# A new order of all engines' calls, and a compaction with the queries on the partitions, in a macaron block with relative attention

**Profiler page.** The page is one execution under the profiler, slowest core; times in us unless marked ns, Lnnn a source line. Parts: engine busy times, 40 slices in busy tenths (PEclk is TensorE's granted clock), DMA queues, the critical chain, the costliest instruction groups (busy, mean ns, idle before and its releaser), DMA issues.

```text
span 140.8 us, 6586 instructions; the slowest of 8 cores (136.8 to 140.8 us)
## 1 busy us (share of the span) xinstructions
PE 124.3 (88%) x3020; PEld 107.6 (76%) x3020; DVE 111.5 (79%) x163; ACT 91.6 (65%) x122; POOL 28.0 (20%) x47
## 2 busy tenths in 40 slices
PE   0079988889999999978999999999999999899773
PEld 0057955478999899867888998799889888787462
DVE  5387266965799999997969799999999999444822
ACT  3025916889869999897688569839957565911041
POOL 8439044203850000000000000260000016000220
DMA  4797952336993191370000000000000000000001
GB/s 106 130 268 139 313 159 60 88 88 129 219 247 84 45 172 18 84 140 9 5 5 5 5 0 5 5 5 0 5 5 23 7 5 5 5 19 5 0 0 37
DMA packets 20378, 9.31 MB, mean 66 GB/s; under 512 B 14208, under 2 KB 19840, under 8 KB 20224
## 3 DMA queue, kind: packets, MB, share of 16 engines
q1 hardware_dynamic: 20352, 8.91, 26.7%
HBM read 6.28 MB, written 2.62 MB: 63 GB/s over the span
## 4 chain that ended last, share of the span: by engine, by line
PE 78%; DVE 9%; ACT 5%; DMA 3%; issue 3%; POOL 1%; ACTq 0%; DVEq 0%; POOLq 0%
PE ps_s L437 14%; PE ps_s L430 11%; PE ps_x L479 7%; PE ps_x L501 6%; PE ps_x L451 5%; PE ps_x L459 5%; PE ps_s L566 4%; PE ps_s L442 4%; DMA weights<-x 3%; PE ps_s L479 3%; PE ps_x L575 3%; PE ps_x L553 2%; PE ps_x L528 2%; ACT weights L750 2%; PE ps_x L543 2%
## 5 line engine op out<-in xcount | busy, mean ns | idle before, releaser
L742 ACT COPY weights<-ps_s 128x1024 f32<-128x1024 f32 x32 | 31.8, 1020 | 10.3 <-PE ps_s L437 9.4
L1062 DVE TENSOR_TENSOR weights<-weights,mb 128x2048 f32<-128x2048 f32 (+1 forms) x17 | 36.8, 2174 | 0.0
L750 ACT ACTIVATE weights<-weights 128x2048 f32<-128x2048 f32 (+1 forms) x17 | 30.8, 1817 | 3.5 <-DVE weights L1062 3.5
L430 PE MATMUL ps_s<-qh,k 128*128 128x64 bf16 x512 | 25.6, 193 | 0.8 <-DVE k L315 0.5
L437 PE MATMUL ps_s<-qq,tr 128*128 128x32 bf16 x640 | 26.2, 194 | 0.0
L430 PEld LDWEIGHTS ps_s<-qh,k 128*128 128x128 bf16 x512 | 21.0, 98 | 3.7 <-issue 1.2
L437 PEld LDWEIGHTS ps_s<-qq,tr 128*128 128x128 bf16 x640 | 22.4, 100 | 0.0
L1038 DVE TENSOR_TENSOR mtmp<-weights 128x1024 f32<-128x1024 f32 x15 | 18.3, 1217 | 1.8 <-ACT weights L742 1.6
L1310 POOL TENSOR_TENSOR rstd<-var,minus_half 128x1 f32<-128x1 f32 x4 | 2.6, 654 | 82.1 <-DVE var L1086 82.1
L1053 DVE TENSOR_REDUCE top<-ps_x 128x4 f32<-128x512 f32 x16 | 10.9, 682 | 2.8 <-PE ps_x L451 2.8
L501 PE MATMUL ps_x<-weights,tv 128*32 128x64 f32 x640 | 12.0, 221 | 0.2 <-ACT weights L750 0.2
(11 more groups left out here) (145 smaller groups left out, 186.6 us busy)
## 6 DMA issues: line engine op xcount, KB each, us to landing
tv<-relv_ext SPq DMA_DIRECT2D x1, 1536.0 KB, 10.0
qq<-stack_q SPq DMA_DIRECT2D x6, 256.0 KB, 5.2
stack_q<-weights SPq DMA_DIRECT2D x6, 192.0 KB, 3.5
qh<-stack_q SPq DMA_DIRECT2D x6, 128.0 KB, 4.5
weights<-stk SPq DMA_DIRECT2D x1, 576.0 KB, 7.9
stack_q<-weights SPq DMA_DIRECT2D x6, 96.0 KB, 2.5
w_sb<-w SPq DMA_DIRECT2D x2, 256.0 KB, 4.5
stack_q<-weights SPq DMA_DIRECT2D x3, 128.0 KB, 2.7
```

The lines of the kernel that those rows point to most:

```text
L430: pe.matmul(bank[:, 2 * UQ * a:2 * UQ * (a + 1)], k2[:, a, P * c:P * c + P], qh[:, g % 2, 2 * a:2 * a + 2, UQ * j:UQ * j + UQ], start=(a = ...
L742: act.copy(dst, src).then_inc(evacuated, 1)
L750: act.activation(v, v, ACT.Exp, scale=SCALE).then_inc(exped, 1)
L1062: dve.tensor_tensor(v, v, m, ALU.subtract).then_inc(shifted, 1)
```

**Timings so far.**

- time, median of 3 runs: 142.44 us (142.3 to 142.63)
- profiled execution, its own time: 142.77 us
- span of its slowest core: 140.8 us
- spans of the 8 cores: 136.8 to 140.8 us
- granted clock of TensorE: 0.999 to 1.000 of full speed
- PE busy: 124.3 us (88%)
- DVE busy: 111.5 us (79%)
- ACT busy: 91.6 us (65%)
- POOL busy: 28.0 us (20%)
- chain that ended last: PE 78%, DVE 9%, ACT 5%, DMA 3%

**Reference program.**

```python
x = x + 0.5 * ffn(layernorm(x))                # 128 -> 512 -> relu -> 128
x = x + attention(layernorm(x))                # 16 heads of 8
x = x + 0.5 * ffn(layernorm(x))                # the same weights again

def attention(x):
    q, k, v = proj(Wq, bq), proj(Wk, bk), proj(Wv, bv)
    idx = clip(r[None, :] - r[:, None], -128, 128) + 128
    scores = (einsum('bhqd,bhkd->bhqk', q, k) + einsum('bhqd,qkd->bhqk', q, rel_k[idx])) / sqrt(8)
    w = softmax(scores)
    out = einsum('bhqk,bhkd->bhqd', w, v) + einsum('bhqk,qkd->bhqd', w, rel_v[idx])
    return out @ Wo.T + bo
```

**Change tried.** The constants `spread` and `gather` become one `gather` of 144 columns. `compact` now has the outputs as the stationary operand and the constants as the moving one: queries come out on the partitions, 128 columns of attention and 16 of sums, in two matmuls in place of four. The reciprocal is then 128x16, its product is broadcast over the 8 columns of a head, and the result is transposed on PE (`turn_attention`) and copied by ACT (`copy_attention`) ahead of the projection. `project_values` makes the values once, in one bank that both `near_values` (ACT) and `far_values` (DVE) read, the latter behind the former. The loads of the last group's queries wait between their four steps. The run of filler matmuls near the end goes from 4 to 2. And the calls of PE, ACT and DVE stand in a new order; of it, the beginnings and ends on PE and DVE are shown.

```diff
-WARM_NORM, WARM_SPLIT, WARM_END = (7, 3), 8, 4
+WARM_NORM, WARM_SPLIT, WARM_END = (7, 3), 8, 2
...
-    spread = np.zeros((P, 2, P), np.float32)
-    gather = np.zeros((P, 2, P), np.float32)
+    gather = np.zeros((P, 2, P + H), np.float32)
     for h in range(H):
         quad, place, region = seat(h)
+        gather[32 * quad + SUM_ROW + place, region, P + h] = 1
         for d in range(HD):
-            spread[32 * quad + SUM_ROW + place, region, HD * h + d] = 1
             gather[32 * quad + HD * place + d, region, HD * h + d] = 1
 
...
-        rden, attT = sb("rden", [P, P]), sb("attT", [P, P])
+        rden, att, attT = sb("rden", [P, H]), sb("att", [P, P]), sb("attT", [P, P])
...
-            src, dst = ps_x[:, 512 * (2 + n):512 * (3 + n)].rearrange("p (c h d) -> p c h d", c=NC, d=HD), (v_pad, v_far)[n]
+            src, dst = ps_o(0).rearrange("p (c h d) -> p c h d", c=NC, d=HD), (v_pad, v_far)[n]
...
-        def load_queries(sp, g):
+        def load_queries(sp, g, pause=False):
 
             q = slice(P * g, P * g + P)
             for hp in range(2):
                 rows = slice(HALF * hp, HALF * hp + HALF)
+                if pause and hp:
+                    sp.wait_ge(scored, NC * (UPG * (g - 1) + 1) + 2)
                 sp.dma_start(qh[rows, g % 2].rearrange("r (a hp) q -> r hp a q", hp=2)[:, hp],
                              stack_q[0].rearrange("(a hp) d c s -> hp (d c) a s", hp=2)[hp][:, :, q]
                              ).then_inc(q_ready[g], 16)
+                if pause:
+                    sp.wait_ge(scored, NC * (UPG * (g - 1) + hp) + NC)
                 sp.dma_start(qq[rows, g % 2], stack_q[1 + hp].rearrange("h d c s -> (d c) h s")[:, :, q]
                              ).then_inc(q_ready[g], 16)
 
@@ -351,7 +354,7 @@
             sp.wait_ge(q_stored, 2 * N_STORED)
             for g in range(2, NC):
                 sp.wait_ge(scored, NC * UPG * (g - 1))
-                load_queries(sp, g)
+                load_queries(sp, g, pause=g == NC - 1)
...
             def project_values():
 
-
-                for n in range(2):
-                    for c in range(NC):
-                        mm = pe.matmul(ps_x[:, 512 * (2 + n) + P * c:512 * (2 + n) + P * c + P], xnT[1][:, P * c:P * c + P],
-                                       wv_sb[:], start=True, stop=True)
-                    mm.then_inc(v_done, 1)
+                for c in range(NC):
+                    mm = pe.matmul(ps_o(0)[:, P * c:P * c + P], xnT[1][:, P * c:P * c + P], wv_sb[:], start=True, stop=True)
+                mm.then_inc(v_done, 1)
...
             def compact(G):
 
+
                 pe.wait_ge(o_copied, G + 1)
                 if G < NC - 1:
 
                     at_least(pe, fin_made, G)
-                for n, rows in enumerate((spread, gather)):
-                    for region in range(2):
-                        mm = pe.matmul(post(G, n), rows[:, region, :], o_sb[:, region, :],
-                                       start=(region == 0), stop=(region == 1))
-                    mm.then_inc(compacted, 1)
+                for region in range(2):
+                    mm = pe.matmul(post(G, 0, P + H), o_sb[:, region, :], gather[:, region, :],
+                                   start=(region == 0), stop=(region == 1))
+                mm.then_inc(compacted, 1)
+
+            def turn_attention(G):
+
+                pe.wait_ge(att_made, G + 1)
+                pe.transpose(post(G, 2), att[:], ident).then_inc(att_turned, 1)
 
             def project(G):
-                pe.wait_ge(att_made, G + 1)
+                pe.wait_ge(attT_made, G + 1)
                 pe.matmul(post(G, 0), attT[:], wo_sb[:], start=True, stop=True).then_inc(projected, 1)
...
             scores(0, (2, 3))
-            project_later_queries()
             scores(1, (0, 1))
             scores(1, (2, 3))
             turn(0)
             scores(2, (0, 1))
+            spread_max(0)
             scores(2, (2, 3))
-            spread_max(0)
+            project_later_queries()
             scores(3, (0, 1))
             turn(1)
             scores(3, (2, 3))
+            spread_max(1)
             scores(4, (0, 1))
...
             relative(12)
+            select(2)
             relative(13)
-            up(1)
-            select(2)
+            down(1)
             relative(14)
+            compact(2)
             values(3, CHUNK_HALVES[3][0])
-            down(1)
             relative(15)
             values(3, CHUNK_HALVES[3][1])
-            compact(2)
+            turn_attention(2)
             select(3)
             project(2)
             compact(3)
+            turn_attention(3)
+            transpose_x2(2)
+            project(3)
+            up(2)
             warm(WARM_END, ps_r)
-            project(3)
-            transpose_x2(2)
-            up(2)
             transpose_x2(3)
+            up(3)
             down(2)
-            up(3)
             down(3)
...
+            def copy_attention(G):
+                act.wait_ge(att_turned, G + 1)
+                at_least(act, projected, G)
+                act.copy(attT[:], post(G, 2)).then_inc(attT_made, 1)
...
-                dve.wait_ge(v_done, 2)
+                dve.wait_ge(v_done, 1)
+                dve.wait_ge(v_laid[0], 4)
...
             def invert_sums(G):
-                dve.wait_ge(compacted, 2 * G + (1 if G == NC - 1 else 2))
-                dve.reciprocal(rden[:], post(G, 0)).then_inc(rden_made, 1)
+                dve.wait_ge(compacted, G + 1)
+                at_least(dve, att_made, G)
+                dve.reciprocal(rden[:], post(G, 0, P + H)[:, P:P + H]).then_inc(rden_made, 1)
 
             def attention(G):
                 dve.wait_ge(rden_made, G + 1)
-                dve.wait_ge(compacted, 2 * G + 2)
-                dve.tensor_tensor(attT[:], post(G, 1), rden[:], ALU.mult).then_inc(att_made, 1)
+                at_least(dve, att_turned, G)
+                dve.tensor_tensor(att[:].rearrange("p (h d) -> p h d", d=HD),
+                                  post(G, 0).rearrange("p (h d) -> p h d", d=HD),
+                                  rden[:].unsqueeze(2).to_broadcast([P, H, HD]), ALU.mult).then_inc(att_made, 1)
...
             top_of(0)
             pair_max(1)
             unit_max(1)
+            shift(0)
+            top_of(1)
             pair_max(2)
             unit_max(2)
-            top_of(1)
-            shift(0)
             pair_max(3)
+            top_of(2)
             unit_max(3)
+            shift(1)
             pair_max(4)
-            top_of(2)
+            top_of(3)
+            shift(2)
             unit_max(4)
-            shift(1)
+            shift(3)
+            top_of(4)
             pair_max(5)
-            top_of(3)
             unit_max(5)
-            shift(2)
             pair_max(6)
-            top_of(4)
+            top_of(5)
             unit_max(6)
             far_values()
-            shift(3)
-            top_of(5)
             pair_max(7)
+            top_of(6)
...
+            shift(13)
+            top_of(15)
             mask(2, range(2))
-            top_of(15)
-            second_norm(1)
             shift(14)
             shift(15, LAST_HALVES[0])
+            finish(1)
             shift(15, LAST_HALVES[1])
-            finish(1)
-            mask(3, range(2))
             invert_sums(2)
             attention(2)
+            mask(3, range(2))
             second_residual(2)
             second_moments(2)
             invert_sums(3)
@@ -1244,8 +1266,8 @@
             second_residual(3)
             second_moments(3)
             second_norm(3)
+            relu_rest()
             finish(2)
-            relu_rest()
             finish(3)
```

More of the change, by code:

```diff
@@ L95, in small_constants @@
     return np.ascontiguousarray(np.concatenate(
-        [ident, part, own.reshape(P, -1), spread.reshape(P, -1), gather.reshape(P, -1), sel.reshape(P, -1)], axis=1))
+        [ident, part, own.reshape(P, -1), gather.reshape(P, -1), sel.reshape(P, -1)], axis=1))
 def stack_constants():
@@ L112 @@
 C_PART, C_OWN = P, P + PARTS
-C_SPREAD = C_OWN + 2 * QUAD
-C_SEL = C_SPREAD + 4 * P
+C_GATHER = C_OWN + 2 * QUAD
+C_SEL = C_GATHER + 2 * (P + H)
 SEL_K, SEL_R, SEL_N = 0, 6, 18
@@ L143, in build @@
         part = cst_sb[:, C_PART:C_OWN]
-        own = cst_sb[:, C_OWN:C_SPREAD].rearrange("p (a b) -> p a b", a=2)
-        spread = cst_sb[:, C_SPREAD:C_SPREAD + 2 * P].rearrange("p (a b) -> p a b", a=2)
-        gather = cst_sb[:, C_SPREAD + 2 * P:C_SEL].rearrange("p (a b) -> p a b", a=2)
+        own = cst_sb[:, C_OWN:C_GATHER].rearrange("p (a b) -> p a b", a=2)
+        gather = cst_sb[:, C_GATHER:C_SEL].rearrange("p (a b) -> p a b", a=2)
         sel = cst_sb[:, C_SEL:CW].rearrange("p (a b c) -> p a b c", a=2, b=3)
@@ L218, in ps_o, with post @@
             return ps_x[:, 1024:1536] if G < NC - 1 else ps_s[:, 3 * COLS:4 * COLS]
-        def post(G, i):
+        def post(G, i, n=P):
             if G == NC - 1:
```

(236 more changed lines are left out.)

**Estimate beforehand.** It took DVE and PE, both nearly full in the loop, as the bound, with DVE's work or holes setting the last shift and the tail. 142.4 less 2 (loop) and 3 (tail) gave 137.4 us, 135.2 to 140.4 in eight of ten.

**Effect.** The edit cost 1.0% of the run time.

The changed kernel takes 144.06 us (median of 7 runs; 142.63 us before, also of 7 runs). The ratio is 1.0104 with a 95% interval of 1.0052 to 1.0155, so it is slower by about 1%, where 5 us less was forecast. The slowest core now takes 142.2 us from its first to its last instruction, but two of the eight take only 136.1 and 136.4 us, less than any core before (136.8 to 140.8 us).

A forecast was written before the change was run, and what follows sets the result against it.

The forecast's parts named there:

- Forecast 137.4 us, faster with a chance of 0.88: Whole kernel: 142.4 us less 2 and 3 us; chance of the same time 0.03, of slower 0.09.
- The loop gains 2 us: Loop over 16 units: two shorter reciprocals take 1.4 us off DVE, values projected once halve 1.79 us on PE, holes close.
- Holes of DVE close because early units are shifted sooner: Loop: sooner early shifts should close some of DVE's holes, 1.0 us in 60 to 70 us and 1.8 us in 70 to 80 us.
- A reciprocal of 128x16 takes about 0.25 us: DVE, loop and tail: estimated about 0.25 us against 0.96 us for 128x128; two of four stand in the loop.
- little is left net where they stand in a row: Tail: two shorter reciprocals save 1.4 us, but added transposes and copies, 0.27 us each, cost about 1.1 us.
- The tail gains 3 us: Tail, from order: second down-projection leaves; third group's compaction and attention precede the last values, sparing the last chain a wait.
- The second down-projection left the tail as forecast: Tail: the second down-projection, 1.09 us, was to leave the stretch behind the last exponent.
- The strongest way to a slower end: shifts that stall, which would end near 143.7 us: Shifts follow maxima by one unit, far values wait on ACT; 14 stalls of 0.45 us add 6.3 us; slower: 0.09.

**Why the prediction was wrong.**

The main cause of the outcome is one moved call and what hangs on it. The change puts the projection of the later queries (two matmuls of 0.38 us on PE) behind unit 2 instead of behind unit 0, and its two casts on ACT likewise. Behind it hangs a chain over POOL, a store to DRAM and a load back, which delivers the queries of group 2, first needed by unit 8. POOL's wait for the first of the casts grows from 7.6 to 13.6 us and the loads start at 53.0 instead of 46.3 us. PE reaches unit 8 at 58.9 us on the slowest core and waits 3.4 us there for them (0.9 to 3.8 us over the eight cores). With these calls put back alone the changed kernel took 138.4 us in place of 144.06 us; the same move made alone in the kernel before took it from 142.4 us, its time in the runs beside it, to 149.0 us.

Point by point:

- *Forecast 137.4 us, faster with a chance of 0.88.* Measured 144.06 us against 142.63 us, ratio 1.0104 (1.0052 to 1.0155). The step that failed is the sum for the loop: the prediction priced operations on PE and DVE and put the chain behind the later queries at nothing, without a reason. That chain runs over POOL, which had no work at all from 50 to 90 us before, and the DMA. Off the path it was, but with less slack than the 6.7 us by which the change delayed the loads: on the slowest core before, the loads had landed by 54 us and PE began unit 8 at 56.8 us, some 3 us of slack, and on one core (7) PE already waited 0.6 us.
- *The loop gains 2 us.* It lost. The longest loop of the eight cores went from 92.1 to 95.6 us (from the first scores against near keys to the first values of the last group). With the later queries early again it took 90.0 us (median of the cores; 91.2 us before), so the saving without the wait is about 1.2 us. It has the forecast sign, but hardly the forecast reason. In the kernel before, PE stood 0.5 to 1.4 us on five cores behind the first matmul of the first group's values, for nothing that the profile shows; their loops took 91.1 to 92.1 us, those of the three other cores 90.2 us. With the queries early no core has that stand, and all take 89.9 to 90.5 us. So the loop gained some 0.3 us where there had been no stand. What ended the stand was not tested.
- *What the wait costs.* Against those 90.0 us, each core's excess can be set beside PE's wait. Two cores with 0.9 and 1.9 us of wait kept the clock and lost 0.9 and 2.0 us: the wait and nothing more. The slowest core waited 3.4 us and lost 5.6 us; the other 2.2 us go with a granted clock of 0.50 (1.2 GHz) from 62 to 68 us. A second core with its mean clock of 0.976 lost 2.0 us beyond its wait, the four with 0.988 lost 1.0 to 1.4 us. With 16 filler matmuls in the wait the clock stayed at 1.00 and the time fell to 142.7 us, by 1.0 us (from the ratios) or 1.4 us (from the medians). So of the 5.7 us between 144.06 and 138.4 us the clock has 1.0 to 2.2 us, and the wait the rest.
- *Holes of DVE close because early units are shifted sooner.* This is not shown. DVE's 8.23 us in 70 to 80 us became 10.00 us, but other work falls into that stretch, since all behind unit 8 comes later. With the later queries early DVE worked 9.65 and 9.71 us in 60 to 70 and 70 to 80 us (9.00 and 8.23 us before), but 9.11 us in 50 to 60 us (10.00 us before), each on the slowest core; and that core had PE's stand of 1.4 us in 62 to 64 us before. In the change as it was, PE came to unit 8 at 58.9 us (56.8 us before), 2 us later, while the loads of its queries started 6.7 us later, so DVE got a larger hole, from 62 to 68 us.
- *A reciprocal of 128x16 takes about 0.25 us.* It took 0.25 us (0.96 us for 128x128). The transpose took 0.33 us and the copy 0.27 us, near the 0.27 us given to each, so little is left net where they stand in a row, as was said. The compaction had no term; it fell from 1.10 to 0.69 us on PE for the third group.
- *The tail gains 3 us.* It gained 2.4 us on all eight cores, counted from the first values of the last group (19.2 to 16.8 us), and 1.9 us counted from the end of the last exponent (17.3 to 15.4 us on the slowest core). The order brought it: with the new operations in the order from before, the tail took 19.5 us where the clock held. The second down-projection left the tail as forecast: it starts at 123.12 us and takes 1.09 us, and the third group's compaction follows at 124.80 us (0.69 us), ahead of the last group's values at 125.49 us. But PE still has to do both, and now does them within the loop, where it is full; the prediction counted the move as pure gain.
- *The strongest way to a slower end: shifts that stall, which would end near 143.7 us.* That figure is close to the 144.06 us by coincidence. The shifts of the slowest core waited 0.4 us in all, not 6.3 us, and among DVE's waits there is none of the far values for the near ones.

What stays open: how the gain of 4 us, which the change has with its queries early, divides between the shorter operations, the new order and the paused loads (the new operations and paused loads in the old order took 146.9 us, with a wait and a low clock of that mix's own), why PE stood in the values before, and why the loads of group 2 land at different times on the eight cores.

The Trainium skill bears on two steps. The page "TensorE: Matmul & The Clock Gate" of the Trainium skill, section "HAM oscillation — how this bites in real kernels", says that a wait for a DMA can let the clock be throttled, so that the work behind the wait starts at the low one; the trace agrees, with 0.50 behind a wait of 3.4 us and 1.00 in the same stretch when fillers stood in the wait. The page "Perfetto Trace Analysis" of the Trainium skill, section "Optimization Strategy", advises to look for what blocks the engine in its gaps and for how those dependencies can start sooner; here that gap reads "PE waits for the load of queries, 3.4 us", and starting the dependency two units sooner was worth 5.7 us.

**What to carry to other kernels.**

When calls are reordered, follow each moved call to its last reader, over idle engines and DRAM too, and compare the delay with the slack there: a projection of two matmuls of 0.38 us, moved by two units, cost 5.7 us, since a chain of POOL, store and load stood between it and the engine that is full. Price a wait of TensorE together with the clock behind it; filler matmuls in the wait help to tell the two apart. And compare all cores before explaining a gain of the slowest: here 1.4 us of its time before was a stand that three of the eight cores never had.

**What the runs showed of the hardware.**

The fall of the clock differed from core to core of one execution, with the same program: waits of 0.9 and 1.9 us left it at 1.000, waits of 2.0 to 3.8 us came with means of 0.976 to 0.988, and the worst wait (3.8 us) not with the lowest mean. The chain through DRAM took long: on the slowest core 2.7 us from the last store's issue to its landing and 6.6 us for the last load of 256 KB, where the load of x, 256 KB too, took 3.9 us at the start. And PE can stand where the profile names nothing that it waits for: 0.5 to 1.4 us behind one matmul, on five of the eight cores of one execution of the kernel before and not at all on the three others.
